# A fused attention and mixture-of-experts kernel: the prologue's loads, statistics and projections reordered, and one GpSimd multiply moved behind a norm

**Profile.** The page is one execution under the profiler, slowest core; times in us unless marked ns, Lnnn a source line. Parts: engine busy times, 40 slices in busy tenths (PEclk is TensorE's granted clock), DMA queues, the critical chain, the costliest instruction groups (busy, mean ns, idle before and its releaser), DMA issues.

```text
span 331.0 us, 6098 instructions
## 1 busy us (share of the span) xinstructions
PE 322.6 (97%) x2217; PEld 216.9 (66%) x2217; DVE 253.5 (77%) x398; ACT 213.8 (65%) x311; POOL 269.5 (81%) x182
## 2 busy tenths in 40 slices
PE   7889999999999999999999999999998999999996
PEld 6666665565748475665757484756693648888785
DVE  5979579988869796979678696969647457489476
ACT  2646587684949484766759494958633755587863
POOL 4739999998968996998888887879797699588773
PEclk9999999999999999999999999999999999999999
DMA  4360001111020211001010111010110107100531
GB/s 131 109 196 0 2 0 22 32 20 32 4 64 4 49 19 34 18 20 34 18 34 18 35 18 36 17 36 5 32 32 5 33 13 220 57 2 0 146 130 47
DMA packets 23570, 14.28 MB, mean 43 GB/s; under 512 B 13555, under 2 KB 18601, under 8 KB 23541
## 3 DMA queue, kind: packets, MB, share of 16 engines
q1 hardware_dynamic: 23245, 13.76, 15.5%
q10 hardware_dynamic: 296, 0.13, 0.1%
HBM read 13.14 MB, written 0.74 MB: 42 GB/s over the span
## 4 chain that ended last, share of the span: by engine, by line
PE 88%; POOL 4%; DVE 4%; DMA 1%; ACT 1%; issue 1%; SPq 0%; DVEq 0%; POOLq 0%
PE xo L596 22%; PE sc L572 21%; PE sc L481 6%; PE sc L482 5%; PE sc L483 5%; POOL psum_acc L1548 4%; PE mx L522 3%; PE xo L522 3%; PE sc L582 2%; PE xo L697 2%; PE sc L596 2%; PE mx L482 2%; PE mx L481 2%; PE mx L483 1%; PE mx L814 1%; DVE normed L1138 1%
## 5 line engine op out<-in xcount | busy, mean ns | idle before, releaser
L1548 POOL TENSOR_TENSOR psum_acc<-psum_acc,probs 111x1024 f32<-111x1024 f32 x40 | 98.6, 2465 | 5.0
L950 ACT ACTIVATE probs<-sc 111x1024 f32<-111x1024 f32 x94 | 93.3, 1026 | 14.0 <-PE sc L582 9.1
L572 PE MATMUL sc<-q_pair,k_pair 64*111 64x512 f32 x564 | 85.5, 407 | 0.0
L596 PE MATMUL xo<-probs,v_sb 111*64 111x512 f32 x360 | 80.6, 596 | 0.0
L1159 DVE TENSOR_REDUCE part_max<-mx 128x4 f32<-128x888 f32 x48 | 51.6, 1075 | 34.6 <-PE mx L522 34.6
L1548 POOL TENSOR_TENSOR psum_acc<-probs 111x1024 f32<-111x1024 f32 x16 | 38.4, 2397 | 19.7 <-ACT probs L950 19.4
L596 PEld LDWEIGHTS xo<-probs,v_sb 111*64 111x64 f32 x360 | 24.5, 137 | 44.1 <-issue 43.1
L572 PEld LDWEIGHTS sc<-q_pair,k_pair 64*111 64x111 f32 x564 | 42.4, 171 | 14.5 <-ACT probs L950 4.2
L1159 DVE TENSOR_REDUCE part_max<-xo 128x4 f32<-128x888 f32 x45 | 48.7, 1082 | 0.8
L954 ACT COPY o_t<-xo 128x512 f32<-128x512 f32 x15 | 8.8, 585 | 54.4 <-PE xo L596 54.4
L1555 POOL TENSOR_TENSOR psum_acc<-psum_acc,normed 111x1024 f32<-111x1024 f32 x12 | 28.6, 2382 | 12.7 <-DVE normed L1181 10.4
(11 more groups left out here) (294 smaller groups left out, 647.6 us busy)
## 6 DMA issues: line engine op xcount, KB each, us to landing
spread<-score_rows SPq DMA_DIRECT2D x16, 256.0 KB, 5.2
recips<-recip_rows SPq DMA_DIRECT2D x30, 128.0 KB, 2.9
w_raw<-in_L_ffn_W SPq DMA_DIRECT2D x8, 128.0 KB, 2.2
x_tok<-in_x SPq DMA_DIRECT2D x2, 256.0 KB, 3.1
wv_raw<-in_L_xattn_Wkv SPq DMA_DIRECT2D x4, 128.0 KB, 2.5
wout_sb<-in_L_xattn_Wout SPq DMA_DIRECT2D x1, 512.0 KB
wqk_raw<-in_L_xattn_Wq SPq DMA_DIRECT2D x7, 64.0 KB, 1.9
wqk_raw<-in_L_xattn_Wkv SPq DMA_DIRECT2D x7, 64.0 KB, 2.1
```

What stands on the lines that cost most here:

```text
L572: mm = pe.matmul(tile_ps(s, kt)[0:KP, h, :], k_pair[r, s % QKB, k_part, at], q_pair[r, s % QKB, q_part, :], start=(fresh and k_part + q_pa ...
L596: mm = pe.matmul(out_ps(s)[h * HD:(h + 1) * HD, :], v_sb[0:KP, s // 2 % 2, kt, at:at + HD], probs[0:KP, e % RING, h, :], start=(kt == 0), ...
L950: act.activation(probs[0:KP, e % RING, :, :], tile_ps(s, kt)[0:KP, :, :], ACT.Exp).then_inc(exp_done, 1)
L1548: pool.tensor_tensor(psum_acc[0:KP, s % 2, :, :], first, probs[0:KP, e % RING, :, :], ALU.add) \
```

**Old kernel.**

- device time, median of 3 (lowest to highest): 332.81 us (332.77 to 333.28)
- profiled execution: time, span: 332.77 us, 331.0 us
- TensorE matmul busy: 322.6 us (97%)
- VectorE busy: 253.5 us (77%)
- ScalarE busy: 213.8 us (65%)
- GpSimd busy: 269.5 us (81%)
- chain that ended last: PE 88%, POOL 4%, DVE 4%, DMA 1%, ACT 1%
- granted TensorE clock: 0.998

**Task.**

```python
# B, N, D = 2, 512, 128; context M = 154; H, HD = 16, 64; E, HID, TOPK = 8, 256, 2
def xattn(x, latents, ...):              # called with x = ctx, latents = layernorm(x)
    x, lat = layer_norm(x, g_m, b_m), layer_norm(latents, g_l, b_l)
    q = lat @ Wq
    k, v = split(concat([x, lat], axis=1) @ Wkv, 2)
    attn = softmax(q_heads @ k_heads.T * HD ** -0.5)
    return (attn @ v_heads) @ Wout
def ffn(t, Wg, W1, b1, W2, b2):
    top2 scores = softmax(t @ Wg), renormalised over the two kept
    return sum over experts of score_e * (relu(t @ W1[e] + b1[e]) @ W2[e] + b2[e])
x = x + xattn(ctx_1024, layernorm(x))
x = x + ffn(layernorm(x))
```

**Patch.** In the prologue, x of batch 0 is loaded in two halves, and ScalarE's queue issues the first Q and K weights ahead of the four gain and bias rows. VectorE takes moments, variance and norm of x half by half; it takes the context's statistics between the norms of the two halves, and their aggregate and variance between the two gained halves of x. GpSimd takes two roots instead of one for x, does the low part of the first weights without a wait for the norms, and takes the context's root right behind it; the identity is finished before its other constants. TensorE's idle products (`keep_awake`) are placed elsewhere. K of step 0, part 1, now goes to bank `o_ps` ahead of V's second half, and K of step 1, part 0, follows maximum product 5. At the far end of the attention, GpSimd waits for the four norms of x1 before it starts `normalise(STEPS - 4)`, the multiply of an output tile.

```diff
-RSTDS = B + 1
+RSTDS = B + 2
+VARS = 2 * B + 1
...
 
 def k_order(n, half):
 
-    return {(0, 0): 1, (1, 0): 2, (0, 1): 3}.get((n, half), 2 * n + half + 1)
+    return 2 * n + half + 1
 
 
 def v_weights(n):
...
 
         @block.sync
         def _(sp):
-            def load_x(b):
-                sp.dma_start(x_tok[:, b], x[b].rearrange("(p t) d -> p t d", p=P)).then_inc(x_in[b], 16)
-
-            load_x(0)
+            for i in range(2):
+                at = slice(2 * i, 2 * i + 2)
+                sp.dma_start(x_tok[:, 0, at], x[0].rearrange("(p t) d -> p t d", p=P)[:, at]) \
+                  .then_inc(x_half_in[i], 16)
             sp.dma_start(rows[0:E * HC, :], b1.rearrange("e (c p) -> (e c) p", p=P)).then_inc(rows_loaded, 16)
             sp.dma_start(ctx_tok[:, :, :, :], ctx_in.rearrange("b (p t) d -> p b t d", p=CP)) \
               .then_inc(ctx_loaded, 16)
...
                                    start=True, stop=True)
                 mm.then_inc(sum_ready, 1)
 
-            def keep_awake(times):
+            def keep_awake(times, bank=sc[:, 1, 1, 0:P]):
                 for _ in range(times):
-                    pe.matmul(sc[:, 1, 1, 0:P], ident[:, :], ident[:, :], start=True, stop=True)
+                    pe.matmul(bank, ident[:, :], ident[:, :], start=True, stop=True)
 
             def turn_inputs(b, n, to):
                 pe.wait_ge(normed1_ready if b else normed_ready, n + 1)
...
             pe.wait_ge(rows_loaded, 16 * 5)
             pe.transpose(o_ps[:, 0:E * HC + 4], rows[:, :], ident[0:E * HC + 4, 0:E * HC + 4]) \
               .then_inc(cols_turned, 1)
-            keep_awake(3)
             for n in range(QT):
                 mm = turn_inputs(0, n, mx[:, n // 2, n % 2 * P:(n % 2 + 1) * P])
                 if n % 2:
                     mm.then_inc(norm_turned, 1)
-            keep_awake(3)
+                    keep_awake(n)
             project_first(pj, 0, N).then_inc(q_ready, 1)
             pe.wait_ge(cols_ready, 1)
             project_base(o_ps)
             for n in range(QT, QT + CT):
                 mm = turn_inputs(0, n, sc[:, 0, 1, (n - QT) * CP:(n - QT + 1) * CP])
             mm.then_inc(norm_turned, 1)
+            keep_awake(2)
             pe.wait_ge(q_hi_done, 1)
             lead(0, 0, mx)
             lead(0, 1, sc[:, 1])
...
             project_v(0, 0, sc[:, 0])
             pe.wait_ge(max_done, 2)
             lead(0, 3, sc[:, 1])
+            pe.wait_ge(kd_lo_done, 2)
             pe.wait_ge(base_lo_done, 1)
-            pe.wait_ge(kd_lo_done, 2)
-            project_k(1, 0, o_ps)
-            pe.wait_ge(v_copied, 1)
-            project_k(0, 1, sc[:, 0, 0, :])
+            project_k(0, 1, o_ps)
             pe.wait_ge(max_done, 3)
             lead(0, 4, mx)
-            pe.wait_ge(k_lo_done, 2)
             pe.wait_ge(kv_hi_ready, 3)
             pe.wait_ge(kv_lo_pool, 1)
+            pe.wait_ge(v_copied, 1)
             project_v(0, 1, sc[:, 0])
             pe.wait_ge(max_done, 4)
             lead(0, 5, sc[:, 1])
+            pe.wait_ge(k_lo_done, 2)
+            project_k(1, 0, o_ps)
             pe.wait_ge(max_done, 5)
+            keep_awake(2, mx[:, 0, 0:P])
             project_k(1, 1, mx[:, 1, :])
             turn_max(0, mx[:, 0, :])
             pe.wait_ge(v_copied, 2)
...
 
         @block.scalar
         def _(act):
+            act.dma_start(wqk_raw[:, 0, 0], wq_pair[:, 0]).then_inc(wqk_loaded[0], 16)
+            act.dma_start(wqk_raw[:, 0, 1], wkv_pair[:, 0]).then_inc(wqk_loaded[0], 16)
             for n, v in enumerate([g_l, b_l, g_m, b_m]):
                 act.dma_start(rows[E * HC + n:E * HC + n + 1, :], v.rearrange("(a d) -> a d", a=1)) \
                    .then_inc(rows_loaded, 16)
-            act.dma_start(wqk_raw[:, 0, 0], wq_pair[:, 0]).then_inc(wqk_loaded[0], 16)
-            act.dma_start(wqk_raw[:, 0, 1], wkv_pair[:, 0]).then_inc(wqk_loaded[0], 16)
 
             def q_high(n, bank=sc[:, 0, 0, :]):
                 act.wait_ge(q_ready, n + 1)
...
             kd_high(0, slice(KB, KD), 2)
             q_high(1, pj)
             copy_v(0, 0, sc[:, 0])
+            k_high(0, 1, o_ps)
+            copy_v(0, 1, sc[:, 0])
             k_high(1, 0, o_ps)
-            k_high(0, 1, sc[:, 0, 0, :])
-            copy_v(0, 1, sc[:, 0])
             k_high(1, 1, mx[:, 1, :])
 
             def second_inputs():
...
                        [(QT + t, ctx_tok[:, b, t, :]) for t in range(CT)]
 
             def variance(b, first, last):
-                scale, eps = (1.0 + EPS, EPS * EPS) if first == 0 else (1.0, EPS)
+                scale, eps = (1.0 + EPS, EPS * EPS) if first < QT else (1.0, EPS)
                 dve.tensor_scalar(var_eps[:, b, first:last], moments[:, b, first:last, 1], scale, eps,
                                   ALU.mult, ALU.add).then_inc(var_ready, 1)
 
-            dve.wait_ge(x_in[0], 16)
-            moments_of(0, input_tiles(0)[0:QT])
-            variance(0, 0, QT)
+            for i in range(2):
+                dve.wait_ge(x_half_in[i], 16)
+                moments_of(0, input_tiles(0)[2 * i:2 * i + 2])
+                variance(0, 2 * i, 2 * i + 2)
+            dve.wait_ge(rstd_ready, 1)
+            apply_norm(0, input_tiles(0)[0:2])
             dve.wait_ge(ctx_loaded, 16)
-            moments_of(0, input_tiles(0)[QT:])
-            variance(0, QT, QT + CT)
-            dve.wait_ge(rstd_ready, 1)
-            apply_norm(0, input_tiles(0)[0:QT])
+            for n, tile in input_tiles(0)[QT:]:
+                ins = dve.bn_stats(stats[0:CP, 0, n, :], tile)
+            ins.then_inc(ctx_stats, 1)
+            dve.wait_ge(rstd_ready, 2)
+            apply_norm(0, input_tiles(0)[2:QT])
             dve.wait_ge(cols_ready, 1)
             g = E * HC
             for i, at in enumerate(X_HALVES):
                 dve.wait_ge(norm_turned, i + 1)
                 dve.tensor_scalar(kv_t[:, 0, at], mx[:, i, 0:N // 2], cols[:, g:g + 1], cols[:, g + 1:g + 2],
                                   ALU.mult, ALU.add).then_inc(kv_ready, 1)
+                if i == 0:
+                    dve.wait_ge(ctx_stats, 1)
+                    for n, tile in input_tiles(0)[QT:]:
+                        ins = dve.bn_aggr(moments[0:CP, 0, n, :], stats[0:CP, 0, n, :])
+                    chained(ins)
+                    variance(0, QT, QT + CT)
             for i, at in enumerate(X_HALVES):
                 dve.wait_ge(kv_hi_ready, i + 1)
                 dve.tensor_tensor(kv_lo[:, 0, at], kv_t[:, 0, at], kv_hi[:, 0, at].bitcast(F32),
                                   ALU.subtract).then_inc(kv_lo_ready, 1)
-            dve.wait_ge(rstd_ready, 2)
+            dve.wait_ge(rstd_ready, 3)
             apply_norm(0, input_tiles(0)[QT:])
             q_low(0, pj)
             dve.wait_ge(base_hi_done, 1)
...
             reduce_max(0, 1, sc[:, 1])
             reduce_max(0, 2)
             reduce_max(0, 3, sc[:, 1])
-            k_low(0, 1, sc[:, 0, 0, :])
+            k_low(0, 1, o_ps)
             reduce_max(0, 4)
             reduce_max(0, 5, sc[:, 1])
             join_max(0)
 
             def second_moments():
-                dve.wait_ge(x_in[1], 16)
+                dve.wait_ge(x1_in, 16)
                 moments_of(1, input_tiles(1))
                 variance(1, 0, QT)
                 variance(1, QT, QT + CT)
...
         @block.gpsimd
         def _(pool):
             pool.memset(ident[:, :], 0.0).then_inc(setup_p, 1)
+            pool.wait_ge(setup_p, 1)
+            pool.affine_select(out=ident[:, :], in_=ident[:, :], compare_op=ALU.not_equal, fill=1.0,
+                               base=0, pattern=[[-1, P]], channel_multiplier=1).then_inc(consts, 1)
             pool.memset(earlier[:, :, :], 1.0).then_inc(setup_p, 1)
             pool.memset(half_power[:, :], -0.5).then_inc(setup_p, 1)
             pool.memset(sel2[:, :, :], 0.0).then_inc(setup_p, 1)
...
             pool.memset(ones_h[:, :], 1.0).then_inc(ones_ready, 1)
             pool.memset(ones_r[:, :].bitcast(F32), 1.0).then_inc(ones_ready, 1)
             pool.wait_ge(setup_p, 4)
-            pool.affine_select(out=ident[:, :], in_=ident[:, :], compare_op=ALU.not_equal, fill=1.0,
-                               base=0, pattern=[[-1, P]], channel_multiplier=1).then_inc(consts, 1)
             pool.affine_select(out=earlier[:, :, :], in_=earlier[:, :, :], compare_op=ALU.is_ge, fill=0.0,
                                base=-1, pattern=[[1, E], [-1, E]], channel_multiplier=0).then_inc(consts, 1)
             pool.affine_select(out=sel2[:, :, :], in_=sel2[:, :, :], compare_op=ALU.not_equal, fill=1.0,
...
                 pool.tensor_tensor(rstd[:, b, first:last], var_eps[:, b, first:last], half_power[:, first:last],
                                    ALU.pow).then_inc(rstd_ready, 1)
 
-            rstd_of(0, 0, QT, 1)
-            pool.wait_ge(normed_ready, QT)
+            rstd_of(0, 0, QT // 2, 1)
+            rstd_of(0, QT // 2, QT, 2)
```

(13 more changed lines are left out.)

**After the run.** About level: a run takes 0.34% less time than it did.

The changed kernel takes 332.08 us (median of six, 331.50 to 332.39) against 332.92 us (332.77 to 333.37). The ratio is 0.9966, with a 95% interval of 0.9955 to 0.9976: faster by 1.13 us, between 0.80 and 1.50 us (the medians differ by 0.84 us). The forecast was 330.6 us.

The account below looks back on a forecast made before the run. The prediction took TensorE's own work to bound the kernel nearly everywhere, with gains only in the prologue and at the norm of x1: 0.3 + 0.95 + 0.9 = 2.15 us, giving 330.6 us, range 329.4 to 331.8.

Parts of the forecast that it names:

- x1: At the norm of x1: with GpSimd's multiply held back, four norms take 1.15 us instead of 2.07; 0.9 us gained.
- TensorE's clock: Slower, chance 0.04: weights delay x and context, TensorE idles into a low granted clock in the prologue; about 334.0 us.
- The order of K: Second part of the prologue: ScalarE makes K's high part about 15.4 us; sixth maximum starts near 18.0, 0.95 us earlier.
- The halves of x: Start of prologue: half of x's norms, about 0.48 us, moves ahead of the context's landing, 0.2 us later; net 0.3 us.
- It should survive to the end: From the prologue and x1 to the kernel's end: all later work waits on these points, so the 2.15 us should survive.

**Why the prediction was wrong.**

The kernel became faster, by 1.13 us (0.80 to 1.50) where 2.2 us were forecast: right in direction, twice too large, and outside the range (329.4 to 331.8 us). The main cause of the measured gain is that GpSimd's multiply of an output tile no longer runs beside VectorE's four norms of x1: they take 1.11 instead of 2.07 us, and with that one wait added alone the kernel took 0.93 us less (0.57 to 1.30). The largest single cause of the miss is a term that the sum did not have: two idle products of TensorE on the chain, 0.49 us. The rest is two terms that were sized too large, by 0.24 and 0.17 us, and a loss at the end of the kernel that one pair of profiles shows and that is not settled.

- **x1 (forecast 0.9 us): right in size.** The norms were forecast at 1.15 us and took 1.11 us; the last step's first score product came 0.92 us earlier with this edit alone. That the whole shortening counted was a near thing: TensorE had waited 0.84 us for the norms, and in the changed kernel its own products end at 253.94 us, 0.15 us after the norms, so they are off the chain now. The Trainium skill, "SBUF — State Buffer", section "SBUF: two separate sides", says that VectorE and GpSimd share a pair of ports, which whichever starts first holds for its whole instruction while the other is blocked, if VectorE's operation runs in a two-port mode or has two inputs in SBUF. The traces agree: GpSimd's multiply started at 252.99 us and took 1.27 us, and the norm that started at 253.06 us lasted 1.30 us, where a norm by itself takes 0.34 us. No run shows in which mode the norm ran.
- **Idle products (forecast nothing): this is the step that failed.** The prediction spoke of TensorE's clock only as a risk and gave no time to the idle products that the change adds. TensorE takes its products in program order. The turn of the context's norms, which ends late, stands ahead of the first maximum product (the first scores whose row maxima VectorE takes), and two idle products of 0.49 us in all were put between the two. With them taken out the first score product of step 0 came 0.47 us earlier and the kernel took 331.14 us (0.9932 of the kernel before, against 0.9966 with them). By these ratios they would cost 1.14 us; the traces show 0.47 us there and 0.58 us at the last step, and what makes up the rest is open. The granted clock was 1.00 with and without them. The second new pair, ahead of the last projection of K for step 1, costs nothing that shows: from the join of the sixth maximum to the score product it is 0.56 us with the pair, and 0.56 us without it when the kernel before has the new order of K.
- **The order of K (forecast 0.95 us): the mechanism was right, the size too large.** Alone it gave 0.71 us between the fourth maximum product and the first score product. The prediction let ScalarE make the high part of K at about 15.4 us, as soon as it had copied V. But the product that it copies comes from TensorE, which makes it behind the fourth maximum product, and that product was done later than the copy of V (15.83 against 15.73 us in that execution). With the 0.33 us taken off by which that execution was late, ScalarE started at 15.54 us, the fifth maximum product at 16.03 us, and the sixth maximum at 18.21 us and not near 18.0 us.
- **The halves of x (forecast 0.3 us): 0.13 us between the two profiled executions.** The prediction missed that the change makes an overlap of its own. With its wait for the norms gone, GpSimd took the low part of the first weights at 5.83 us beside VectorE's norms of the second half, which then took 1.00 instead of 0.60 us. With the wait put back the first score product came 0.22 us earlier. It is the same kind of overlap that the change removed at x1. On the other hand the old prologue scatters (context norms at 9.35 to 10.04 us in four executions, at 9.23 to 9.28 us in three with the new one), and the one trace of before that the forecast was made from was the earliest of the four. So over many executions the halves may be worth more than 0.13 us. In one of the four VectorE waited 0.31 us longer for the context's transfer, a wait that the new prologue no longer has; in the latest of them three idle products ahead of the turns of x took 1.65 instead of 0.94 us.
- **"It should survive to the end": not borne out by the two profiles, and open on average.** 1.30 us are there at the last step's first score product, and 0.7 us at the end of the profiled execution. The rest is lost where VectorE scales the hidden rows of expert 5, which waits for the broadcast of that expert's scores: it starts 0.70 us behind TensorE's product in one profile and 1.32 us in the other, and 0.96 to 1.03 us in four others of either kind. With the broadcasts issued in order of use it is 0.03 us late in either kernel. The forecast did not look at what ends the wait there. With that order in both, the changed kernel leads by 1.50 us instead of 1.13 us, but each of the ratios is known to about 0.4 us to either side only, so whether the transfer takes part of the gain on average is open.

The parts sum, by the traces, to 0.13 (halves) - 0.49 (idle products) + 0.71 (K) + 0.92 (x1) = 1.27 us, against 1.30 us read at the last step.

**What to carry to other kernels.**

Give every instruction that a change adds to a chain a price, idle products too: one that stands between a wait that ends late and the work behind it cost its full length here (0.49 us), and one that ran while its engine would have waited anyway cost nothing. When a wait is taken off GpSimd, ask which VectorE work it now runs beside; a multiply put behind four short norms gave 0.9 us, and the same kind of overlap made anew elsewhere took 0.2 us. When a step is to start earlier, look at every input that it waits for, and not only at the one that ended last so far. Where several transfers go out together, issue them in the order in which they are waited for, and compare how late the consumer starts behind its producer over several profiles before reading a loss from one pair.

**What the runs showed of the hardware beyond that.**

- VectorE's norm of 128x128 f32 took 0.34 us with GpSimd idle; in the changed kernel the longest lasted 0.74 us, beside GpSimd's subtraction of 0.72 us, and the next started when GpSimd had ended (6.56 us, against 5.83 + 0.72 us).
- Eight broadcasts of 256 KB were issued in 3.64 us. VectorE, waiting for the sixth, started 7.67 to 8.18 us behind the first issue. With that broadcast issued third in the changed kernel, VectorE started 7.03 us behind the first issue, and TensorE's product was what it waited for last.
- The three early idle products took 0.94 us in three traces of the old prologue and 1.65 us in one, where the granted clock of the rows reads 1.00 throughout. The first eight, in the kernel before, took 0.46 us each, also at 1.00, against 0.28 us each for the last three. What slows them is not shown.
